# Value products in pairs, a shorter last sum, and half-size gathered tiles in an attention and expert kernel

**Profiler page.** One profiled execution on the slowest core, in us unless ns is written; L12 is line 12 of the kernel. 1 busy time (PEld: TensorE's weight loads), 2 busy tenths in 40 slices (PEclk: granted clock), 3 DMA queues, 4 the chain that ended last, 5 costly groups with the idle time before them and its releaser, 6 DMA issues. The chain is left out here.

```text
span 2350.9 us, 31432 instructions
## 1 busy us (share of the span) xinstructions
PE 2203.5 (94%) x11224; PEld 1630.4 (69%) x11224; DVE 1271.5 (54%) x2215; ACT 1002.3 (43%) x1617; POOL 1543.8 (66%) x1115
## 2 busy tenths in 40 slices
PE   4799999999999999999964999999999999999997
PEld 3456556655666555666533888888788888888886
DVE  5567777778777777777724555543233323332322
ACT  2255555555555555555432222223334343434331
POOL 3288777887788778878873122116876777777672
PEclk8699999999999999999985999999999999999999
DMA  7444443653446434454105122114354444444432
GB/s 223 99 118 119 119 104 92 169 134 98 110 120 159 122 92 123 121 144 110 41 7 200 41 42 63 46 28 170 118 143 123 146 119 144 121 141 121 141 88 27
DMA packets 254795, 261.54 MB, mean 111 GB/s; under 512 B 121264, under 2 KB 213168, under 8 KB 247344
## 3 DMA queue, kind: packets, MB, share of 16 engines
q1 hardware_dynamic: 228496, 167.17, 26.7%
q0 software_dynamic: 25376, 92.17, 13.9%
q10 hardware_dynamic: 768, 0.20, 0.0%
HBM read 169.43 MB, written 89.84 MB: 110 GB/s over the span
## 5 line engine op out<-in xcount | busy, mean ns | idle before, releaser
L603 POOL TENSOR_TENSOR psum_acc<-psum_acc,PT 128x512 f32<-128x512 f32 x576 | 731.2, 1302 | 42.3 <-ACT PT L666 41.3
L666 ACT ACTIVATE PT<-bank 128x512 f32<-128x512 f32 x768 | 453.5, 599 | 485.5 <-PE bank L925 471.1
L785 DVE TENSOR_REDUCE nm<-bank 128x1 f32<-128x512 f32 x768 | 518.6, 686 | 197.9 <-PE bank L901 191.9
L1472 DVE TENSOR_TENSOR bank<-bank,gated 128x512 f32<-128x512 f32 x156 | 109.2, 700 | 565.8 <-PE bank L1505 565.6
L1505 PE MATMUL bank<-hT_hi,ws_hi 128*128 128x512 f32 x936 | 370.8, 396 | 22.5 <-POOL ws_lo L1161 17.5
L1161 POOL TENSOR_TENSOR ws_lo<-raw,ws_hi 128x2304 fp32r<-128x2304 f32 x57 | 304.0, 5346 | 121.9 <-ACT ws_hi L1256 121.6
L1505 PE MATMUL bank<-hT_lo,ws_hi 128*128 128x512 f32 x936 | 371.6, 397 | 0.0
L1505 PE MATMUL bank<-hT_hi,ws_lo 128*128 128x512 f32 x936 | 371.4, 397 | 0.0
L901 PE MATMUL bank<-K,Q 128*128 128x512 f32 x768 | 332.1, 441 | 12.5 <-DVE nm L785 8.5
L924 PE MATMUL bank<-Q,K 128*128 128x512 f32 x768 | 318.2, 414 | 2.5 <-ACT PT L666 2.4
L925 PE MATMUL bank<-Q,K 128*128 128x512 f32 x768 | 302.8, 394 | 0.0
(11 more groups left out here) (181 smaller groups left out, 3071.6 us busy)
## 6 DMA issues: line engine op xcount, KB each, us to landing
g_rows<-g_flat SPq DMA_DIRECT2D x192, 128.0 KB, 3.9
Q<-q_rows SPq DMA_DIRECT2D x72, 256.0 KB, 3.8
K<-k_rows SPq DMA_DIRECT2D x72, 256.0 KB, 5.2
k_rows<-staging SPq DMA_DIRECT2D x24, 512.0 KB, 3.2
q_rows<-staging SPq DMA_DIRECT2D x24, 512.0 KB, 3.1
g_skewed<-g_rows SPq DMA_DIRECT2D x192, 64.0 KB, 2.4
out<-ring SPq DMA_DIRECT2D x9, 768.0 KB, 3.8
w_hi<-w_split SPq DMA_DIRECT2D x33, 192.0 KB, 3.3
```

The costliest lines, as they stand in the source:

```text
L603: nc.gpsimd.tensor_tensor(psum_acc[:, j, :], slot(s[1] - 1) if kt == 1 else psum_acc[:, j, :], slot(s[1]), ALU.add).then_inc(sum_done, 1)
L666: nc.scalar.activation(PT[:, n % PT_BUFS, :], st_ps[n % ST_BANKS][:, :], ACT.Exp).then_inc(exp_done, 1)
L785: nc.vector.tensor_reduce(nm[:, i % 2, i // 2:i // 2 + 1], mx_ps[i % 2][:, :], AX.X, ALU.max, negate=True).then_inc(mx_done, 1)
L1472: nc.vector.tensor_tensor(u_ps[K % 2][:, :], u_ps[K % 2][:, :], gated[:, K % 2, :], ALU.mult).then_inc(hid_done, 1)
```

**Timings so far.**

| what | value |
|---|---|
| time, median of 3 | 2351.99 us (2350.94 to 2353.99) |
| the profiled execution | 2352.72 us, span 2350.9 us, granted clock 0.964 |
| TensorE busy, whole span | 2203.5 us (94%) |
| GpSimd / VectorE / ScalarE busy | 1543.8 / 1271.5 / 1002.3 us |
| 300 to 1200 us (attention) | TensorE busy 880.87 of 900 us, clock 1.00, GpSimd 720.67 |
| 1690 to 2300 us (gathered tiles) | TensorE busy 610.00 of 610 us, clock 1.00, GpSimd 448.16 |
| GpSimd sum of exponentials, L603 | 576 of 1302 ns, 96 of 1315 ns |
| GpSimd low part of a weight piece, L1161 | 57 of 5346 ns |
| GpSimd issue of a scatter, L1197, 1900 to 2350 us | 1575 ns |
| GpSimd issue of a gather, L1186 and L1166, 1900 to 2350 us | 954 and 987 ns |
| weight piece from issue to landing, 1900 to 2350 us | 5.9 us |

**Computes.**

```python
x = x + attention(layernorm(x))      # x: 4 x 1024 tokens x 384 channels, f32; 12 heads of 32
#   attn = softmax(q @ k.T / sqrt(32) + bias_h + bias_w), out = (attn @ v) @ Wp + bp
h = layernorm(x)
prob = sigmoid(h @ router_w + routing_bias)          # 3 routed experts, each token keeps 2
combine = top-2 of prob, divided by their sum
expert(h) = (silu(h @ gate) * (h @ up)) @ down       # 384 -> 768 -> 384
x = x + shared_expert(h) + sum over kept experts of combine * expert(h)
```

**Patch.** The value products are issued for two key tiles in a row, every eight slots, and the timetable's other steps are moved by a few slots. In the last unit GpSimd sums six of the eight key tiles and the ones-matmul takes the other two directly. The 18 gathered tiles of 512 tokens become 15 of 512 and 4 of 256, and everything that works on a gathered tile takes its own number of 128-token parts; the map on the chip is made with more steps. VectorE computes the low part of the first gate piece of the stage, and of the gate pieces of the last three tiles, in two halves; each piece has its own semaphore.

```diff
-LAG, PAIRED = 2, 1
+LAG, PAIRED = 2, 2
 ST_BANKS = 2
 MISC_BANKS = 3
 PT_BUFS = 10
 TILES = HG * QT
 QUADS = TT // 4
-SUMMED = 8
+SUMMED, SUMMED_LAST = 8, 6
 A, B = 0, 1
 G_COLS = 2 * P + SIDE
 G_ROW = 2 * G_COLS
 
-BT_AT, DEN_AT = (-4, -1), 2
-MAX_AT = (0, 1, 2, 2, 3, 4, 5, 6, 8, 8, 9, 10, 11, 12, 12, 14, 15, 15, 16, 16, 17, 19, 20, 21, 22, 22, 23, 23, 24, 25, 26, 26)
-NM_AT = (15, 28)
+BT_AT, DEN_AT = (-3, -2), 2
+MAX_AT = (0, 1, 2, 2, 3, 4, 5, 6, 8, 8, 9, 10, 11, 12, 12, 14, 15, 16, 16, 16, 17, 19, 20, 21, 22, 22, 22, 24, 24, 25, 26, 26)
+NM_AT = (19, 28)
 RECS = 2
-REC_AT, EVAC_AT, HIGH_AT, LOW_AT = (4, 5), 7, 12, 11
-Q_AT = (6, 7)
-G_AT = ((9, 12), (11, 13))
-GIN_AT = (20, 22)
-PROJ_AT = ((19, 23, 26, 30), (18, 23, 27, 31))
-K_AT, KIN_AT = (8, 16), (12.5, 20.5)
-V_AT, VT_AT = (17, 23), (21, 26)
-V_EARLY, VT_EARLY = (17, 22), (19, 27)
-X_AT, LN_AT = (8, 20), (11, 25)
-T_AT = (23, 25, 25, 25, 27, 33, 34, 39)
+REC_AT, EVAC_AT, HIGH_AT, LOW_AT = (4, 6), 8, 9, 13
+Q_AT = (7, 8)
+G_AT = ((9, 12), (11, 14))
+GIN_AT = (23, 21)
+PROJ_AT = ((17, 22, 26, 31), (17, 19, 27, 31))
+K_AT, KIN_AT = (7, 16), (11.5, 27.5)
+V_AT, VT_AT = (16, 23), (23, 26)
+V_EARLY, VT_EARLY = (16, 22), (21, 28)
+X_AT, LN_AT = (3, 20), (14, 25)
+T_AT = (22, 23, 25, 25, 27, 33, 34, 40)
...
-            if j == HG - 1 and 1 <= m % KT < SUMMED:
+            if j == HG - 1 and 1 <= m % KT < (SUMMED if u < NU - 1 else SUMMED_LAST):
                 put(("sum", m), gp=n)
...
-FILLED = 2 * DENSE + ROUTED - 1
+FULL, SHORT = 2 * DENSE - 1, ROUTED + 1
+FILLED = FULL + SHORT
...
-                    pe.wait_ge(sum_done, (u + 1) * SUMS)
+                    alone = [] if u < NU - 1 else range(NU * KT - KT + SUMMED_LAST, NU * KT)
+                    pe.wait_ge(sum_done, (u + 1) * SUMS - HG * len(alone))
+                    for m in alone:
+                        pe.wait_ge(exp_done, HG * (m + 1))
                     for j in range(HG):
-                        last = mm(ps[j * D:j * D + D, :], ones[:, :], psum_acc[:, j, :], start=True, stop=True)
+                        of = [psum_acc[:, j, :]] + [PT[:, (HG * m + j) % PT_BUFS, :] for m in alone]
+                        for n, tile in enumerate(of):
+                            last = mm(ps[j * D:j * D + D, :], ones[:, :], tile, start=n == 0, stop=n == len(of) - 1)
                     last.then_inc(misc_full, 1)
...
+        parts = lambda B: QT if B < DENSE + FULL else QT // 2
+        upto = lambda B: sum(parts(b) for b in range(B))
+        gathered = lambda r: (upto(DENSE + r) - upto(DENSE)) * 16
+        fetched = lambda r: sum(parts(DENSE + q) for q in range(r % 2, r + 1, 2)) * 16
+        by_vector = [(0, 0)] + [(n, 0) for n in range(FULL + 2, FILLED + 1)]
...
             spread(0)
-            for m in range(PIECES):
+            for m in range(1, PIECES):
                 low_part(0, m)
...
             for r in range(FILLED):
                 if r + 2 < FILLED:
                     fetch_tokens(r + 2)
-                for m in range(PIECES):
-                    if r + 1 < FILLED:
+                for m in range(PIECES) if (r + 2, 0) not in by_vector else (1, 0, 2):
+                    if r + 1 < FILLED and (r + 2, m) not in by_vector:
                         low_part(r + 2, m)
                     if r + 2 < FILLED:
                         fetch_weights(r + 2, m)
...
-                    nc.scalar.activation(gated[:, K % 2, :], g_ps[K % 2][:, :], ACT.Silu).then_inc(gated_done, 1)
+                    n = parts(B) * P
+                    nc.scalar.activation(gated[:, K % 2, 0:n], g_ps[K % 2][:, 0:n], ACT.Silu).then_inc(gated_done, 1)
...
+            def low_part(n, m, part, of):
+                cols = slice(part * PIECE // of, (part + 1) * PIECE // of)
+                ve.wait_ge(ws_hid, n * PIECES + m + 1)
+                op = nc.vector.tensor_tensor(ws_lo[:, n % 2, m, cols], raw[:, m, cols], ws_hi[:, n % 2, m, cols].bitcast(F32), ALU.subtract)
+                if part == of - 1:
+                    op.then_inc(ws_ready[m], 1)
...
+            low_part(0, 0, 0, 1)
...
+                    if i in (1, 2) and B > DENSE and (B - DENSE + 2, 0) in by_vector:
+                        low_part(B - DENSE + 2, 0, i - 1, 2)
...
-                for t in range(QT):
+                for t in range(parts(B)):
...
-                        split_mm(ps[K % 2][:, :], [(w_hi[:, q, cut], w_lo[:, q, cut], hT_hi[:, B % 2, q, :], hT_lo[:, B % 2, q, :])
-                                                   for q in range(CK)]).then_inc(full, 1)
-                    if B + 1 < BLOCKS and i in T_AT(B + 1):
+                        cols = slice(0, parts(B) * P)
+                        split_mm(ps[K % 2][:, cols], [(w_hi[:, q, cut], w_lo[:, q, cut], hT_hi[:, B % 2, q, cols], hT_lo[:, B % 2, q, cols])
```

More of the change, by code:

```diff
@@ L1004, in experts @@
         empty = sb("empty", [P, QT, 2], I32)
[L1005 to L1010, removed]
+        steps_i = sb("steps_i", [P, 2 * CHUNKS + 2 * FILLED + PIECES], I32)
+        steps_f = sb("steps_f", [P, 2 * CHUNKS + 2 * FILLED + PIECES])
+        over = sb("over", [P, ROUTED, 2, CHUNKS])
+        pieces_of = sb("pieces_of", [P, ROUTED])
+        pairs_of = sb("pairs_of", [P, ROUTED])
+        until = sb("until", [P, 3])
+        short_of = sb("short_of", [P, 2])
+        gap = sb("gap", [P, 4])
+        tmp = sb("gap_parts", [P, 4])
         beyond = sb("beyond", [P, 2, FILLED])
@@ L1018, in experts @@
         g_ps, u_ps, d_ps = bank[0:2], bank[2:4], bank[4:8]
[L1019 to L1022, removed]
+        hundreds = steps_f[:, 0:2 * CHUNKS]
+        tile_no = steps_f[:, 2 * CHUNKS:2 * CHUNKS + FILLED]
+        tile_row = steps_f[:, 2 * CHUNKS + FILLED:2 * CHUNKS + 2 * FILLED]
+        piece_row = steps_f[:, 2 * CHUNKS + 2 * FILLED:2 * CHUNKS + 2 * FILLED + PIECES]
         const_in = sem("e_const_in")
@@ L1055, in experts @@
         ws_hid = sem("ws_hid")
-        ws_ready = sem("ws_ready")
+        ws_ready = [sem(f"ws_ready{m}") for m in range(PIECES)]
         g_full = sem("g_full")
@@ L1068, in experts @@
         T_AT = lambda B: (IT - 2, IT - 1) if B == DENSE else (0, 1)
+        turned = lambda B, i: [t for t in (2 * T_AT(B).index(i), 2 * T_AT(B).index(i) + 1) if t < parts(B)]
         route_at, count_at = [(0, 2), (1, 2), (1, 4)], [(0, 4), (1, 3), (1, 5)]
@@ L1077, in experts @@
         tables = lambda: slots.rearrange("(r c) n -> r (c n)", c=QT)
+        short_tables = lambda: slots.rearrange("(r c) n -> r (c n)", c=QT // 2)
         block = ctx.enter_context(nc.Block())
@@ L1121, in _ @@
             store_sum(DENSE - 1)
-            sp.wait_ge(y_out, FILLED * QT * 16)
+            sp.wait_ge(y_out, gathered(FILLED))
             for n in range(RING):
@@ L1137, in _ @@
             nc.gpsimd.iota(token_i[:, :], pattern=[[P, QT]], base=0, channel_multiplier=1)
[L1138 to L1141, removed]
+            at = 2 * CHUNKS
+            nc.gpsimd.iota(steps_i[:, 0:CHUNKS], pattern=[[HALF, CHUNKS]], base=0, channel_multiplier=0)
+            nc.gpsimd.iota(steps_i[:, CHUNKS:at], pattern=[[HALF, CHUNKS]], base=HALF // 2, channel_multiplier=0)
+            nc.gpsimd.iota(steps_i[:, at:at + FULL], pattern=[[1, FULL]], base=0, channel_multiplier=0)
+            nc.gpsimd.iota(steps_i[:, at + FULL:at + FILLED], pattern=[[1, SHORT]], base=0, channel_multiplier=0)
+            at += FILLED
+            nc.gpsimd.iota(steps_i[:, at:at + FULL], pattern=[[P, FULL]], base=0, channel_multiplier=1)
+            nc.gpsimd.iota(steps_i[:, at + FULL:at + FILLED], pattern=[[P, SHORT]], base=0, channel_multiplier=1)
+            nc.gpsimd.iota(steps_i[:, at + FILLED:], pattern=[[P, PIECES]], base=PIECES * P, channel_multiplier=1)
             gp.drain().then_inc(gp_const, 1)
@@ L1161, in low_part @@
                 nc.gpsimd.tensor_tensor(ws_lo[:, n % 2, m, :], raw[:, m, :], ws_hi[:, n % 2, m, :].bitcast(F32),
-                                        ALU.subtract).then_inc(ws_ready, 1)
+                                        ALU.subtract).then_inc(ws_ready[m], 1)
             def fetch_weights(r, m):
-                gp.wait_ge(ws_ready, r * PIECES + m + 1)
+                gp.wait_ge(ws_ready[m], r + 1)
                 gp.indirect_dma_start(raw[:, m, :], None, w_all[:, :],
@@ L1178, in fetch_list @@
             def fetch_list(r):
-                gp.indirect_dma_start(listed[:, r].rearrange("p c n -> p (c n)"), None, tables(),
+                n = parts(DENSE + r)
+                gp.indirect_dma_start(listed[:, r, 0:n].rearrange("p c n -> p (c n)"), None, tables() if n == QT else short_tables(),
                                       bass.IndirectOffsetOnAxis(ap=list_at[:, r:r + 1], axis=0)).then_inc(listed_in[min(r, 2)], 16)
@@ L1183, in fetch_tokens @@
                 if r >= 2:
-                    gp.wait_ge(t_full, (DENSE + r - 1) * QT)
-                for c in range(QT):
+                    gp.wait_ge(t_full, upto(DENSE + r - 1))
+                for c in range(parts(DENSE + r)):
```

(83 more changed lines are left out.)

5 lines of the change are left out of this document (3 added, 2 removed).

**After the run.** The kernel now needs 1.7% less time.

The change takes the kernel from 2352.19 us to 2311.77 us (medians of 4 runs each; 2309.45 to 2313.29 after). The ratio is 0.9827, with a 95% interval of 0.9810 to 0.9844: the time falls by 1.7%, about 40 us, clear of the noise but under 2%. The forecast was 2280 us with a range that ended at 2304, so the direction held and the size did not.

What follows compares the result with a forecast made beforehand. The prediction took TensorE to bound both stages that matter, attention and the gathered tiles. Savings of 25 + 9 + 30 + 5 + 4 less 1 made 72 us, so 2280 us, range 2257 to 2304.

Steps and rivals of the forecast that it cites:

- What binds attention: TensorE's stream: Attention: TensorE is busy 881 of 900 us at granted clock 1.00, so what shortens its stream shortens a unit.
- 0.34 us a pair: Attention's value products: about 0.34 us is lost in changing tile shape; pairs halve 192 changes, at most 33 us.
- 8 us lost in bursts: Attention: 2 us bursts of paired value products starve ScalarE and VectorE at times, so 25 of 33 us are counted.
- Last unit, minus 9: End of attention's last unit: eight GpSimd sums fewer (1.3 us each), against extra ones-matmuls, save 9 us.
- Short tiles, minus 30: Gathered tiles: three full ones of 38.66 us become four short ones of 21.5 us, set by GpSimd's work; saves 30 us.
- Last scatters, minus 5: End of the kernel: the last scatters (1.6 to 1.9 us each) halve, saving 5 us.
- First low part to VectorE, minus 4: First gathered tile: the first low part moves to VectorE beside GpSimd, where three in a row held the tile; saves 4 us.
- Longer map and list, plus 1: Gathered tiles' bookkeeping: a nineteenth list fetch and a longer map cost 1 us.

**Why the gain was 40 us and not the forecast 72.**

The main cause: the prediction counted what pairing takes out of TensorE's stream and let only 8 of 33 us be lost to waits. The stream did shrink by 33.6 us, but TensorE's waits between steps, the cost of a lower granted clock in three units included, grew from 57.7 to 84.1 us, so attention up to the last value products ended only 8.9 us earlier, where 25 were expected. The second cause: turning three full gathered tiles into four short ones gained 20.0 us, not 30, because GpSimd's order of work stopped TensorE. Of the 32 us that are missing, attention has 16, the short tiles 10, and the smaller terms the other 6. (Waits are worked out here from the distances between the starts of matmuls: what a distance has above the undisturbed pace and above the change of array shape beside a value product.)

- **What binds attention: TensorE's stream.** The prediction read 881 busy us of 900 as "what shortens its stream shortens a unit". This is the step that failed: 33.6 us less stream made attention 10.1 us shorter. Matmuls overlap and their ends are modelled, so a wait of a few tenths between two of them doesn't appear as idle time. By the distances between starts the kernel before already held 58 us above TensorE's pace; some 16 of them are fixed steps beside transposes and 64-row matmuls, the rest waits, in a timetable whose steps fill one another's latencies.
- **0.34 us a pair.** That a group of value products loses 0.34 us by the change of array shape was right: 33.6 us over 96 fewer changes is 0.35. The page TensorEngine Tiling (Array Packing) of the Trainium skill, section Key Properties, says that changing the tiling mode drains TensorE; the trace agrees as far as that a change costs time: a score matmul starts 0.23 us behind another, but a value group starts 0.33 behind one, and the second matmul after it is late by 0.11. The value products are f32 and the scores fp32r, so the operand type changes too; but the fp32r matmuls on 64 rows also start 0.32 us or more behind a full one and make the second matmul after them late by 0.11, while f32 transposes on the full array start 0.23 behind. The step ahead of the group is thus the shape's; behind transposes the second matmul is late as well (0.31), so the type may have a part in the other.
- **8 us lost in bursts.** Of the 33 us it took out of the stream the prediction wrote off 8, for bursts that starve ScalarE and VectorE. This is the term that was mis-sized, and it isn't one wait: the waits rose by 26.4 us, 11.4 of them in the 19 usual units (0.6 us a unit, against 1.4 of stream saved), 11.8 in the three that also prepare the next tokens, 3.1 in the last two. Pairs put into the old timetable made the whole kernel 17 us slower: the same 34 us less stream, and 55 us more in waits and transposes. At the new slots single products made attention 47 us longer than pairs. In the usual units the most visible part is the start: the value product that stood in the last slots is now in the next unit, and the first maximum waits for Q (15.1 us in all on the page after; between 300 and 1170 us the waits of TensorE name it with 0.2 us before and 10.8 after). But that wait isn't worth its size: with the first maximum moved one slot on it vanished, waits for ScalarE took its place (2.1 to 16.9 us), and attention ended no earlier. With exponentials of half the columns the waits ahead of scores fell by 6.7 us only. So at the old slots it is shown that fewer, longer groups raise the waits between them. That the single groups had been the filler of these stretches is the reading that fits, there and at the new slots, where the waits follow whichever step stands next; which of the moved steps costs what, no run separates.
- **Units with other work.** The sum had no term for the three units that also normalise and transpose the next tokens. They should have shrunk by some 4 us with the others and became 6.3 us longer (157.4 to 163.7 us; 161.4 in a second profile of the same attention). TensorE now stops for 3.4 us in each, ahead of the first transposes that need the second half's statistics, where it stopped for 0.6, and for 1.6 elsewhere. From the start of these statistics to the transposes pass 5.3 us in both kernels; part of what TensorE did meanwhile now stands elsewhere. The granted clock was 0.50 (its lower level, 1.2 GHz) for 20.5 us of these units, not 3.4: an estimated 7 to 8 us more, at half the pace over the time in which TensorE ran. The moved steps make the stop: with them and single value products it is 3.5 us, with pairs at the old slots the waits at this place sum to 0.7 us in all three units.
- **Last unit, minus 9.** The estimate was that eight fewer sums of GpSimd, less the extra ones-matmuls, shorten the end of attention by 9 us. Near: the tail behind the last copy shrank from 16.5 to 9.8 us. The step that was too small is the price of the extra ones-matmuls: with them the ones-matmuls take 5.4 us until the reciprocal starts, not 2.0.
- **Short tiles, minus 30.** The estimate took 21.5 us for each of four short tiles, from GpSimd's work. Measured minus 20.0, of which three full tiles of 38.66 less four short ones would have been 36.8 at TensorE's pace. The matmul's part was right: at 256 columns they start 0.119 us apart, so a short tile is 19.8 us of stream (108 x 0.119 + 36 x 0.174 + 0.66). What was mis-sized is GpSimd's part. Its sum of some 21 us a tile doesn't show the order, and the order counts: the scatters of the tile before (four at the first short tile, then two, 1.9 us apart) stood ahead of the low part of the down piece, and TensorE stood 7.2, 3.0 and 1.1 us before the first down product. After the first two stops it ran at a mean granted clock of 0.66 and at 0.50 (the lower of its two levels, 1.2 GHz) over 4.9 and 4.2 us. With the scatters moved behind, the tiles took 87.7 us up to the last finish, not 99.5, and the kernel 2302.8 us, 9 us less; that shows the order as the cause.
- **Last scatters, minus 5.** Two scatters fewer behind the last finish: right to 1 us, 12.7 to 8.7.
- **First low part to VectorE, minus 4.** VectorE was to work beside GpSimd at the first tile of the expert stage. Wrong, nothing of it reached the second tile. VectorE did it in 2.56 us, but the four additions behind it then ran beside GpSimd's low parts and took 11.76 us, not 6.83. From the landing of the first tokens to the first matmul fed by the second tile's normalised tokens it took 31.4 us before and 32.3 after. The page SBUF — State Buffer of the Trainium skill, section SBUF: two separate sides, says that a VectorE operation with two SBUF inputs and a GpSimd operation that reads SBUF lock the same pair of ports against each other; the trace agrees, the same four additions took 1.96 us while GpSimd was idle.
- **Longer map and list, plus 1.** A nineteenth fetch of a list: right in size (1.25 us for the added fetch); other small shifts in the dense stage, not followed up, made the whole stretch from attention's end to the short tiles come out 0.7 us shorter.

**What to carry to other kernels.**

Where engines are woven by a timetable, the worth of taking work out is not its length: measure the waits between starts, not busy time, and expect the removed work to have been somebody's filler. A grouping and the slots around it have one joint price; neither could be read from a run with only the other. Look at the few units that differ from the rest by themselves: here 3 of 24 held almost half of the added waits. When tiles shrink, list for each engine the order, not only the sum, of its work per tile, and ask which piece the busiest engine needs first.

**What the runs showed of the hardware.**

- A change between fp32r matmuls of 128 columns and f32 matmuls of 32 columns and back costs about 0.35 us, half of it inside the group and half at its edges. At fp32r matmuls on 64 rows the edges look the same (0.32 us or more ahead, 0.34 behind, against 0.23).
- fp32r matmuls with their weight loads start 0.119 us apart at 256 columns and 0.2075 us apart over the mixed stream of a full tile, so half a tile costs just over half (19.8 of 38.66 us).
- VectorE's 128x384 addition of two SBUF operands takes 0.49 us alone and 2.9 us beside GpSimd's subtractions (11.76 us for four).
- Behind stops of TensorE of 7.2 and 3.0 us the granted clock was 0.66 over 4.9 us and 0.50 over 4.2 us; in the run whose stops there were 1.5 and 2.4 us it stayed at 1.00. Around the three stops of 3.4 us in attention it was 0.50 for 3.4 to 6.8 us each time, and 128-column transposes started 0.21 us apart there, 0.11 elsewhere.
